# First edges' features from two rounded parts of h's rows, one comparison for both one-hots, and a new order on VectorE

## The chip, the cores and the metric

One core of a Trainium2 chip runs the kernel. The metric is the device time of one execution in microseconds (us). TensorE (PE in the profile) multiplies, with its weight loads shown apart (PEld); VectorE is DVE, ScalarE is ACT, GpSimd is POOL, and SyncE (SP) issues most DMAs. Each engine works its own instruction stream in order and waits on semaphores for the others.

## The reference, cut to what matters

```python
h = relu(layernorm(x))                                    # x: 256 x 1024, float32
feat = concatenate([h[edge_src], h[edge_dst]], axis=1)    # 8448 edges
e_hh = relu(feat[:128] @ W_hh + b_hh)                     # the first 128 edges: weights 2048 x 1024
e_oo = relu(feat[128:768] @ W_oo + b_oo)                  # the next 640
e_ho = relu(feat[768:] @ W_ho + b_ho)                     # all others
logit = (concatenate([e_hh, e_oo, e_ho]) @ W_a + b_a)[:, 0]
alpha = softmax of logit over the edges with one edge_dst
z = segment_sum(alpha * h[edge_src], edge_dst)
out = x + concatenate([relu([h, z][:64] @ W_hn + b_hn), relu([h, z][64:] @ W_on + b_on)])
```

## The kernel before

Products in float32 are made of three rounded (fp32r) products. Each operand is split into a high part (a rounded copy, made by ACT) and a low part (the operand less its high part, made by DVE or POOL), and hi*hi, lo*hi and hi*lo are summed in PSUM. The weights come in chunks of 128 x 1024, numbered n: 0 to 7 are `OO_S` (W_oo's source half), 8 to 15 `OO_D`, 16 to 23 `HO_S`, 24 to 31 `HO_D`, and so on. A chunk n is loaded by SP into a ring of six buffers `w_raw`, which waits for the low part of chunk n-6; then `high_part(n)` on ACT and `low_part(n)` on DVE (some chunks on POOL, L388) split it, and `node_product` multiplies it with all 256 rows of h (transposed, also split).

A product with all nodes instead of all edges gives tables, from which an edge's row is picked with one-hot matrices. The first 128 edges are different: their features themselves are built and multiplied with W_hh (`hh_unit`). They come about as follows. `few_hots(t)` on DVE makes the two one-hot matrices of the edge tile t (t = 0 is the tile of the first 128 edges), one comparison for each end, with 256 node numbers; `few_transposes` on PE turns them and `few_transposed` on ACT takes them to SBUF as `fewT`. Then `edge_features` on PE multiplies h's rows (float32, unsplit) with the transposed one-hots of tile 0: 16 sets of 128 columns, two matmuls each, into PSUM banks 4 to 7. `edge_high` on ACT and `edge_low` on DVE split the result into `edgeT_hi` and `edgeT_lo`. PE waits for all four low parts (`edgeT_ready`) before it starts the product `OO_D`, which writes the same banks.

Meanwhile the other edges are sorted into buckets: `members`, `running_sums`, `buckets`, `places`, `slots` and `lots_group` on DVE, with the routes (L397 to L408) on POOL, which wait for `buckets` and for the bias's low part.

The order on each engine is written out by hand. In the stretch that matters:

- PE: `OO_S` chunks 0 to 7, with `ranks` after chunk 1, `few_transposes` after 4 and 5, `edge_features` after 6; then `OO_D`, then `HO_S`.
- DVE: the low parts of `OO_S` and `OO_D`, and between them the pieces named above, in the order that the diff shows. After `edge_low` come `low_part(OO_D + 2)`, `slots()`, and `low_part(OO_D + 3)`; then, up to `low_part(OO_D + 7)`, two `table_low` and two `lots_group`.
- POOL: after small set-up work, the comparison of the first tile's numbers with themselves (`equal`, `same`, L376 to L380), then the routes, then nothing until the sort has come through.

Of the kernel before, what the change touches and what calls it, by code (L numbers as in the profile page):

```python
# [5 lines left out]
ALU = mybir.AluOpType  # L6
ACT = mybir.ActivationFunctionType
AX = mybir.AxisListType
F32 = mybir.dt.float32
# [4 lines left out]
P = 128  # L14
# [11 lines left out]
def gnn_kernel(nc, x, src, dst, w_edge, b_edge, w_a, b_a, w_node, b_node, out, ids_wide, e_types, n_first):  # L26

    N, D = x.shape
    E = src.shape[0]
    NT = N // P  # L30
    KC = D // P
# [12 lines left out]
    with ctx:  # L44
# [102 lines left out]
        win_rows = table[:, :, :, :, :].rearrange("p a t i d -> p (a t i d)")  # L147
        DST, SRC = 0, 1
        out_sb = h_sb
# [16 lines left out]
        def z_tile(b, t):  # L166
# [6 lines left out]
        (ids_in, first_in, same_ready, idle_ready, small_one, small_in, bias_in, consts, bias_zero, bias_hi, bias_lo, dve_step, pool_step, ids_f, ids_T, ids_ready,  # L173
         var_ready, std_ready, norm_ready, h_ready, hT_done, hT_hi, hT_lo,
         second_done, hi_ready, lo_ready, lo_pool, chunk_used, tb_hi, tb_lo,
# [7 lines left out]
             "ids_in first_in same_ready idle_ready small_one small_in bias_in consts bias_zero bias_hi bias_lo dve_step pool_step ids_f ids_T ids_ready "  # L183
             "var_ready std_ready norm_ready h_ready hT_done hT_hi hT_lo "
             "second_done hi_ready lo_ready lo_pool chunk_used tb_hi tb_lo "
# [34 lines left out]
        def bc(a, shape, axis):  # L220
            v = a.rearrange("p (u n) -> p u n", u=1) if axis == 2 else a.rearrange("p (n u) -> p n u", u=1)
            return v.broadcast_to(shape)
# [26 lines left out]
        def lot_tiles(g):  # L249
            return slice(2 * g, min(2 * g + 2, ST))  # L250

        block = ctx.enter_context(nc.Block())
# [55 lines left out]
        def _(pool):  # L308
# [70 lines left out]
            own(ins)  # L379
            tt(same, equal[:, 0, :], equal[:, 1, :], ALU.mult).then_inc(same_ready, 1)  # L380
            pool.wait_ge(upto_ready, 1)
            pool.wait_ge(bias_lo, 1)
# [53 lines left out]
        def _(act):  # L436
# [34 lines left out]
            def h_high(k):  # L471
                act.wait_ge(hT_done, k + 1)
                nc.scalar.copy(h_hi[:, k, :], psum[:, 4 + k, :]).then_inc(hT_hi, 1)  # L473

            def edge_high():
                to = edgeT_hi.rearrange("p (k a) e -> p k (a e)", a=4)
                for k in range(4):
                    act.wait_ge(edgeT_done, k + 1)
                    nc.scalar.copy(to[:, k, :], psum[:, 4 + k, :]).then_inc(edgeT_hi_ready, 1)

# [4 lines left out]
            def few_transposed(first, upto):  # L485
                for t in range(first, upto):
                    act.wait_ge(few_tr_done, t + 1)
                    nc.scalar.copy(fewT[:, t, :, :].rearrange("p c e -> p (c e)"), psum[:, 4 + t % 4, :]).then_inc(fewT_ready, 1)
# [60 lines left out]
            high_part(OO_S + 6)  # L549
            high_part(OO_S + 7)  # L550
            few_transposed(0, 4)
            high_part(OO_D)
# [145 lines left out]
        def _(dve):  # L698
# [62 lines left out]
            def edge_low():  # L761
                to = edgeT_lo.rearrange("p (k a) e -> p k (a e)", a=4)
                high = edgeT_hi.rearrange("p (k a) e -> p k (a e)", a=4)
                for k in range(4):
                    dve.wait_ge(edgeT_hi_ready, k + 1)
                    nc.vector.tensor_tensor(to[:, k, :], psum[:, 4 + k, :], high[:, k, :].bitcast(F32),
                                            ALU.subtract).then_inc(edgeT_ready, 1)

            def few_hots(t):
                for a, end in ((DST, 1), (SRC, 0)):  # L770
                    to = few_hot[:, t - 1, a, :] if t else hh_hot[:, a, :]
                    ins = nc.vector.tensor_scalar(to, iota_row[:, :], ids[:, end, t:t + 1], None, ALU.is_equal)
                ins.then_inc(few_hot_ready, 1)

# [151 lines left out]
            low_part(OO_S + 7)  # L926
            buckets()
            low_part(OO_D)
            places()
            bias_low()  # L930
            low_part(OO_D + 1)
            edge_low()
            low_part(OO_D + 2)
            slots()
# [115 lines left out]
        def _(pe):  # L1050
# [122 lines left out]
            def edge_features():  # L1173
                pe.wait_ge(fewT_ready, FEW)
                for j in range(2 * KC):
                    of_dst, k = j // KC, j % KC
                    for t in range(NT):
                        ins = nc.tensor.matmul(psum[:, 4 + j // 4, (j % 4) * P:(j % 4 + 1) * P],  # L1178
                                               h_sb[:, t, k * P:(k + 1) * P], fewT[:, 0, 2 * (1 - of_dst) + t, :].bitcast(F32),
                                               start=(t == 0), stop=(t == NT - 1), skip_group_check=True)  # L1180
                    if j % 4 == 3:
                        ins.then_inc(edgeT_done, 1)
# [30 lines left out]
            def ids_across():  # L1213
                pe.wait_ge(bucketed_ready, 1)
                for i, a in enumerate((1, 0)):
                    ins = nc.tensor.transpose(p_ids[:, i * P:(i + 1) * P], bucketed[:, a, :], ident[:, :])
                ins.then_inc(ids_done, 1)
# [193 lines left out]
```

## Time and profile before

| | |
|---|---|
| median of 3 runs | 335.29 us (333.97 to 335.36) |
| profiled execution, its time | 334.07 us |
| profiled execution, its span | 332.3 us |
| PE busy | 317.2 us (95% of the span) |
| DVE busy | 256.7 us (77%) |
| ACT busy | 193.5 us (58%) |
| POOL busy | 212.0 us (64%) |
| granted TensorE clock, mean | 0.998 |

The span runs from the first to the last instruction that the profiler recorded; the execution's time has 1.8 us more around it. Busy times overlap between engines. A row of the timeline gives start, duration, engine, source line, operation, what it writes and reads, and how many instructions were merged; in brackets stands the idle time before it and who ended it. An instruction's duration includes the time in which it is held up after it was issued, and neighbours overlap by about 0.08 us.

### The profile page before, as it was taken

How to read it: one execution, taken by the hardware profiler on the slowest of the kernel's cores; microseconds unless marked ns; L12 is line 12 of the kernel's file. 1: busy time of each engine (PE TensorE's matmuls, PEld its weight loads, DVE VectorE, ACT ScalarE, POOL GpSimd, SP SyncE). 2: the span in 40 equal slices, each digit the busy share in tenths (PEclk: the TensorE clock that was granted, in tenths of full speed). 3: DMA queues.
4: the chain of work that ended last, by engine and by line, in shares of the span. 5: the costliest groups of instructions: out<-in, count | busy, mean ns of one | idle time of the engine just before them, and what ended most of it. 6: DMA issues, size and time to landing. Idle time of an engine off the chain costs nothing.

```text
span 332.3 us, 4912 instructions
## 1 busy us (share of the span) xinstructions
PE 317.2 (95%) x1543; PEld 259.5 (78%) x1543; DVE 256.7 (77%) x352; ACT 193.5 (58%) x336; POOL 212.0 (64%) x269
## 2 busy tenths in 40 slices
PE   7899999999999999999999999999978899999994
PEld 5678988788888878778788787877866688888883
DVE  5799889958752559948778878878899779935696
ACT  2945463352211229878788777777867585552821
POOL 3774398200019223997999999979983069995550
PEclk9999999999999999999999999999999999999999
DMA  7876323363231332765544543433332015676444
GB/s 281 296 280 231 124 82 126 126 192 126 101 110 56 122 124 78 264 223 179 175 139 138 170 158 118 164 122 107 95 115 70 2 63 189 235 269 247 154 172 126
DMA packets 20668, 51.11 MB, mean 154 GB/s; under 512 B 2293, under 2 KB 7364, under 8 KB 20644
## 3 DMA queue, kind: packets, MB, share of 16 engines
q1 hardware_dynamic: 20154, 50.08, 44.0%
q0 software_dynamic: 400, 0.68, 0.9%
q8 instruction: 14, 0.23, 0.3%
q14 instruction: 10, 0.08, 0.1%
q10 hardware_dynamic: 90, 0.04, 0.0%
HBM read 49.70 MB, written 1.09 MB: 153 GB/s over the span
## 4 chain that ended last, share of the span: by engine, by line
PE 79%; DVE 13%; ACT 4%; issue 2%; DMA 1%; ACTq 0%; DVEq 0%
PE psum L1074 54%; PE psum L1277 19%; DVE psum L793 5%; PE psum L1178 2%; PE psum L1354 2%; DVE table L789 1%; DVE w_lo L745 1%; DMA pairs<-in_x 1%; DVE scratch L892 1%; DVE scratch L893 1%; PE psum L1325 1%; DVE parts L712 1%; DVE nfT_lo L759 1%; ACT h_sb L446 1%; ACT table L507 1%
## 5 line engine op out<-in xcount | busy, mean ns | idle before, releaser
L793 DVE SCALAR_TENSOR_TENSOR psum<-psum,wa_row 128x1024 f32<-128x1024 f32 (+1 forms) x82 | 98.6, 1227 | 35.0 <-PE psum L1277 21.4
L1277 PE MATMUL psum<-table,hotT 128*128 x300 | 88.1, 418 | 6.0 <-DVE psum L793 4.6
L461 ACT CAST w_hi<-w_raw 128x1024 fp32r<-128x1024 f32 x52 | 54.0, 1050 | 30.2 <-PE psum L1074 29.2
L388 POOL TENSOR_TENSOR w_lo<-w_raw,w_hi 128x1024 fp32r<-128x1024 f32 x21 | 54.2, 2589 | 25.6 <-ACT w_hi L461 25.6
L415 POOL TENSOR_SCALAR scratch<-iota_win,bucketed 128x64 f32<-128x64 f32 x75 | 35.7, 476 | 47.4 <-ACT bucketed L518 37.7
L1277 PEld LDWEIGHTS psum<-table,hotT 128*128 128x128 f32 x300 | 51.4, 189 | 15.5 <-issue 8.6
L1074 PE MATMUL psum<-w_hi,nfT_hi 128*128 128x512 f32 x176 | 56.9, 397 | 1.0 <-ACT nfT_hi L473 0.5
L1074 PE MATMUL psum<-w_lo,nfT_hi 128*128 128x512 f32 x176 | 55.9, 391 | 0.1
L1074 PE MATMUL psum<-w_hi,nfT_lo 128*128 128x512 f32 x156 | 49.7, 391 | 0.0
L745 DVE TENSOR_TENSOR w_lo<-w_raw,w_hi 128x1024 fp32r<-128x1024 f32 x31 | 39.4, 1277 | 3.7 <-ACT w_hi L461 3.3
L620 ACT ACTIVATE scratch<-scratch,logit 128x64 f32<-128x64 f32 x75 | 25.9, 345 | 23.3 <-DVE psum L793 20.2
L1074 PEld LDWEIGHTS psum<-w_hi,nfT_hi 128*128 128x128 f32 x176 | 32.2, 188 | 8.9 <-POOL w_lo L388 1.3
L1074 PEld LDWEIGHTS psum<-w_lo,nfT_hi 128*128 128x128 f32 x176 | 33.0, 188 | 7.6 <-DVE w_lo L745 0.5
L1074 PEld LDWEIGHTS psum<-scratch 128*128 128x128 f32 (+1 forms) x210 | 32.1, 163 | 8.6 <-issue 2.3
L388 POOL TENSOR_TENSOR few<-w_raw,few 128x1024 fp32r<-128x1024 f32 x14 | 37.6, 2695 | 0.0
L416 POOL TENSOR_SCALAR scratch<-iota_win,bucketed 128x64 f32<-128x64 f32 x75 | 34.9, 465 | 0.0
L1074 PEld LDWEIGHTS psum<-w_hi,nfT_lo 128*128 128x128 f32 x156 | 29.2, 188 | 6.6 <-DVE nfT_lo L759 0.3
L612 ACT ACTIVATE hotT<-pairs 128x256 fp32r<-128x256 bf16 x75 | 30.5, 408 | 2.2 <-PE psum L1277 1.7
L1074 PE MATMUL psum<-scratch 128*128 128x64 f32 (+1 forms) x210 | 29.8, 243 | 0.7 <-ACT scratch L620 0.7
L604 ACT ACTIVATE pairs<-pairs,minus_no 128x512 bf16<-128x512 bf16 (+1 forms) x38 | 26.7, 704 | 3.4 <-DMA pairs<-ids_wide 3.4
L388 POOL TENSOR_TENSOR table<-w_raw,table 128x1024 fp32r<-128x1024 f32 x7 | 18.1, 2616 | 15.4 <-ACT table L461 15.4
L1074 PE MATMUL psum<-few,nfT_hi 128*128 128x512 f32 x76 | 22.2, 398 | 0.0
(206 smaller groups left out, 436.0 us busy)
## 6 DMA issues: line engine op xcount, KB each, us to landing
w_raw<-in_L_gnn_W_oo SPq DMA_DIRECT2D x16, 512.0 KB, 4.8
w_raw<-in_L_gnn_W_ho SPq DMA_DIRECT2D x16, 512.0 KB, 3.3
w_raw<-in_L_gnn_W_hh SPq DMA_DIRECT2D x16, 512.0 KB, 3.9
w_raw<-in_L_gnn_W_hn SPq DMA_DIRECT2D x16, 512.0 KB, 3.3
w_raw<-in_L_gnn_W_on SPq DMA_DIRECT2D x16, 512.0 KB, 3.3
pairs<-ids_wide SPq DMA_DIRECT2D x37, 128.0 KB, 3.4
pairs<-in_x SPq DMA_DIRECT2D x2, 512.0 KB, 3.6
w_raw<-in_x SPq DMA_DIRECT2D x2, 512.0 KB, 4.8
```

The lines of the kernel that those rows point to most:

```text
L388: tt(slot_of(n)[1], w_raw[:, n % RAW, :], slot_of(n)[0].bitcast(F32), ALU.subtract).then_inc(lo_pool, 1)
L415: ts(added[:, q, 1, :], iota_win[:, :], bucketed[:, 1, t:t + 1], None, ALU.is_equal)
L416: ts(src_hot[:, q, :], iota_win[:, :], bucketed[:, 0, t:t + 1], None, ALU.is_equal).then_inc(hot_ready, 1)
L461: nc.scalar.copy(slot_of(n)[0], w_raw[:, n % RAW, :]).then_inc(hi_ready, 1)
L604: nc.scalar.activation(lot, lot, ACT.Abs, bias=minus_no[:, 0:1]).then_inc(lot_apart, 1)
L612: nc.scalar.activation(hotT[:, t % 3, :, :].rearrange("p a e -> p (a e)"), lot_ids[t // 2 % 4][:, t % 2 * 2 * P:(t % 2 + 1) * 2 * P], ACT. ...
L620: nc.scalar.activation(added[:, q, 0, :], added[:, q, 1, :], ACT.Copy, scale=logit[:, q:q + 1]).then_inc(scaled_ready, 1)
L745: nc.vector.tensor_tensor(slot_of(n)[1], w_raw[:, n % RAW, :], slot_of(n)[0].bitcast(F32), ALU.subtract).then_inc(lo_ready, 1)
L793: return nc.vector.scalar_tensor_tensor(out=z, in0=z, scalar=0.0, in1=w, op0=ALU.max, op1=ALU.mult, accum_out=to)
L1074: return nc.tensor.matmul(to, left, right, start=start, stop=stop, skip_group_check=True)
L1178: ins = nc.tensor.matmul(psum[:, 4 + j // 4, (j % 4) * P:(j % 4 + 1) * P], h_sb[:, t, k * P:(k + 1) * P], fewT[:, 0, 2 * (1 - of_dst) + t, ...
L1277: ins = nc.tensor.matmul(pz[b][:, h * BANK:(h + 1) * BANK], hotT[:, t % 3, a, :], win_rows[:, h * BANK:][:, bass.ds(at, BANK)], start=(a = ...
```

## The change

Three things are changed.

1. The rows of h are split once more, untransposed: `row_high(t)` on ACT (two copies of 128 x 1024, rounded, right after `high_part(OO_S + 7)`) and a loop of two subtractions of 128 x 1024 on POOL, right after `same` and ahead of the wait for `buckets`. The parts, `rows_hl`, lie in a half of `table` that is not yet in use. `edge_features` multiplies both parts with the one-hots of both ends at once: 8 sets of 256 columns, four fp32r matmuls each. PE now also waits for both low parts of the rows (`rows_lo`). The order of the columns in PSUM changes with it, and `edge_high` and `edge_low` read a bank through a rearranged view; there are still four of each, of 512 columns.
2. `few_hots(t)` makes both one-hots in one `tensor_tensor` comparison of 512 elements, in place of two `tensor_scalar` of 256. `SRC` and `DST` change their numbers for it (0 and 1, as the ids lie).
3. On DVE `buckets` and `places` move. Before: `low_part(OO_S + 7)`, `buckets`, `low_part(OO_D)`, `places`, `bias_low`, `low_part(OO_D + 1)`, `edge_low`. After: `low_part(OO_S + 7)`, `low_part(OO_D)`, `bias_low`, `low_part(OO_D + 1)`, `buckets`, `edge_low`, `places`.

```diff
-        DST, SRC = 0, 1
+        SRC, DST = 0, 1
+
+        rows_hl = table[:, 1, :, :, :]
...
+        def edge_bank(b):
+            return psum[:, 4 + b, :].rearrange("p (k a e) -> p a k e", k=2, a=2)
+
+        def edge_part(to, b):
+            return to.rearrange("p (a k) e -> p a k e", a=2)[:, :, 2 * b:2 * b + 2, :]
...
             tt(same, equal[:, 0, :], equal[:, 1, :], ALU.mult).then_inc(same_ready, 1)
+            for t in range(NT):
+                pool.wait_ge(rows_hi, t + 1)
+                tt(rows_hl[:, t, 1, :], h_sb[:, t, :], rows_hl[:, t, 0, :].bitcast(F32), ALU.subtract).then_inc(rows_lo, 1)
             pool.wait_ge(upto_ready, 1)
...
+            def row_high(t):
+                nc.scalar.copy(rows_hl[:, t, 0, :], h_sb[:, t, :]).then_inc(rows_hi, 1)
+
             def edge_high():
-                to = edgeT_hi.rearrange("p (k a) e -> p k (a e)", a=4)
-                for k in range(4):
-                    act.wait_ge(edgeT_done, k + 1)
-                    nc.scalar.copy(to[:, k, :], psum[:, 4 + k, :]).then_inc(edgeT_hi_ready, 1)
+                for b in range(4):
+                    act.wait_ge(edgeT_done, b + 1)
+                    nc.scalar.copy(edge_part(edgeT_hi, b), edge_bank(b)).then_inc(edgeT_hi_ready, 1)
...
             high_part(OO_S + 7)
+            row_high(0)
+            row_high(1)
             few_transposed(0, 4)
...
             def few_hots(t):
-                for a, end in ((DST, 1), (SRC, 0)):
-                    to = few_hot[:, t - 1, a, :] if t else hh_hot[:, a, :]
-                    ins = nc.vector.tensor_scalar(to, iota_row[:, :], ids[:, end, t:t + 1], None, ALU.is_equal)
-                ins.then_inc(few_hot_ready, 1)
+                nc.vector.tensor_tensor(few_hot[:, t - 1, :, :] if t else hh_hot[:, :, :], bc(iota_row[:, :], [P, 2, N], 2),
+                                        bc(ids[:, :, t], [P, 2, N], 1), ALU.is_equal).then_inc(few_hot_ready, 1)
...
             low_part(OO_S + 7)
-            buckets()
             low_part(OO_D)
-            places()
             bias_low()
             low_part(OO_D + 1)
+            buckets()
             edge_low()
+            places()
             low_part(OO_D + 2)
...
             def edge_features():
                 pe.wait_ge(fewT_ready, FEW)
-                for j in range(2 * KC):
-                    of_dst, k = j // KC, j % KC
-                    for t in range(NT):
-                        ins = nc.tensor.matmul(psum[:, 4 + j // 4, (j % 4) * P:(j % 4 + 1) * P],
-                                               h_sb[:, t, k * P:(k + 1) * P], fewT[:, 0, 2 * (1 - of_dst) + t, :].bitcast(F32),
-                                               start=(t == 0), stop=(t == NT - 1), skip_group_check=True)
-                    if j % 4 == 3:
+                pe.wait_ge(rows_lo, NT)
+                ends_of = fewT[:, 0, :, :].rearrange("p (a c) e -> p c a e", a=2)
+                for k in range(KC):
+                    for i in range(2 * NT):
+                        t, part = divmod(i, 2)
+                        ins = mm(psum[:, 4 + k // 2, k % 2 * N:(k % 2 + 1) * N].rearrange("p (a e) -> p a e", a=2),
+                                 rows_hl[:, t, part, k * P:(k + 1) * P], ends_of[:, t, :, :], start=(i == 0), stop=(i == 2 * NT - 1))
+                    if k % 2:
                         ins.then_inc(edgeT_done, 1)
```

## Rows read from the trace of the kernel before

**Rows 1.** The page: busy time, share of the span, instructions

```profile
PE 317.2 (95%) x1543; PEld 259.5 (78%) x1543; DVE 256.7 (77%) x352; ACT 193.5 (58%) x336; POOL 212.0 (64%) x269
```

**Rows 2.** The chain that ended last, 15 to 75 us: start, us, what

```profile
35.66 7.14 PE psum L1178 x64
```

**Rows 3.** Timeline of PE around the edges' features and OO_D's last chunk

```profile
35.49 7.30 PE L1178 MATMUL psum<-few,h_sb 128*128 128x128 f32 x64
42.55 0.71 PE L1074 MATMUL psum<-w_hi,nfT_hi 128*128 128x512 f32 x2
...
45.37 0.63 PE L1074 MATMUL psum<-bias_hl,pick 128*128 128x512 f32 x2
...
64.95 0.61 PE L1074 MATMUL psum<-w_hi,nfT_lo 128*128 128x512 f32 x2
65.55 0.73 PE L1074 MATMUL psum<-w_hi,nfT_hi 128*128 128x512 f32 x2
```

**Rows 4.** Timeline of DVE: the low parts of OO_D's chunks 3 and 7

```profile
51.80 1.29 DVE L745 TENSOR_TENSOR w_lo<-w_raw,w_hi 128x1024 fp32r<-128x1024 f32 x1
...
64.28 1.22 DVE L745 TENSOR_TENSOR w_lo<-w_raw,w_hi 128x1024 fp32r<-128x1024 f32 x1
```

**Rows 5.** Waits of the weight loads on PE, 40 to 70 us

```profile
PEld psum L1074 <- DVE w_lo L745: 0.4, 1, 0.4
```

**Rows 6.** Timeline of PE: the first scatter products, fp32r, 256 columns

```profile
107.08 0.40 PE L1074 MATMUL psum<-few_scaled,few 128*128 128x256 f32 x2
...
108.51 3.89 PE L1074 MATMUL psum<-table,few 128*128 128x512 f32 x16
```

**Rows 7.** Timeline of DVE, 17.5 to 44.5 us

```profile
17.56 1.27 DVE L759 TENSOR_TENSOR nfT_lo<-psum,nfT_hi 128x512 fp32r<-128x512 f32 x2
18.76 1.23 DVE L745 TENSOR_TENSOR w_lo<-w_raw,w_hi 128x1024 fp32r<-128x1024 f32 x1
19.92 0.60 DVE L772 TENSOR_SCALAR hh_hot<-iota_row,ids 128x256 fp32r<-128x256 f32 x2
...
20.97 1.21 DVE L745 TENSOR_TENSOR w_lo<-w_raw,w_hi 128x1024 fp32r<-128x1024 f32 x1
...
25.93 1.35 DVE L772 TENSOR_SCALAR few<-iota_row,ids 128x256 fp32r<-128x256 f32 x4
27.20 1.21 DVE L745 TENSOR_TENSOR w_lo<-w_raw,w_hi 128x1024 fp32r<-128x1024 f32 x1
28.33 1.48 DVE L772 TENSOR_SCALAR few<-iota_row,ids 128x256 fp32r<-128x256 f32 x4
29.73 1.21 DVE L745 TENSOR_TENSOR w_lo<-w_raw,w_hi 128x1024 fp32r<-128x1024 f32 x1
...
39.27 1.30 DVE L766 TENSOR_TENSOR nfT_lo<-psum,nfT_hi 128x512 fp32r<-128x512 f32 x2
...
44.40 1.23 DVE L745 TENSOR_TENSOR w_lo<-w_raw,w_hi 128x1024 fp32r<-128x1024 f32 x1 [0.25 <-ACT w_hi L461]
```

**Rows 8.** Timeline of ACT: the transposed one-hots of tiles 0 to 3

```profile
28.40 2.06 ACT L488 CAST few<-psum 128x512 fp32r<-128x512 f32 x4 [1.91 <-PE psum L1169]
```

**Rows 9.** Timeline of POOL: set-up's end, then a late stretch

```profile
28.93 0.46 POOL L380 TENSOR_TENSOR pairs<-pairs 128x128 f32<-128x128 f32 x1
...
143.54 7.11 POOL L388 TENSOR_TENSOR w_lo<-w_raw,w_hi 128x1024 fp32r<-128x1024 f32 x3
```

**Rows 10.** Timelines of POOL and of DVE, 132 to 139 us

```profile
132.70 2.87 POOL L388 TENSOR_TENSOR w_lo<-w_raw,w_hi 128x1024 fp32r<-128x1024 f32 x1 [1.70 <-ACT w_hi L461]
...
133.24 2.89 DVE L892 TENSOR_TENSOR scratch<-pairs,scratch 128x512 f32<-128x512 f32 x1
136.16 2.78 DVE L893 SCALAR_TENSOR_TENSOR scratch<-scratch,ba_col 128x512 f32<-128x512 f32 x1
```

**Rows 11.** Timeline of POOL: one step of the routes

```profile
44.66 2.29 POOL L397 TENSOR_SCALAR pairs<-iota_row,by_bucket 1x75 f32<-1x75 f32 x1
```

**Rows 12.** Who waited for whom: us in total, times, longest

```profile
POOL scratch L415 <- ACT bucketed L518: 37.7, 1, 37.7
```

More of the change, by code:

```diff
@@ L173, in gnn_kernel @@
         (ids_in, first_in, same_ready, idle_ready, small_one, small_in, bias_in, consts, bias_zero, bias_hi, bias_lo, dve_step, pool_step, ids_f, ids_T, ids_ready,
-         var_ready, std_ready, norm_ready, h_ready, hT_done, hT_hi, hT_lo,
+         var_ready, std_ready, norm_ready, h_ready, rows_hi, rows_lo, hT_done, hT_hi, hT_lo,
          second_done, hi_ready, lo_ready, lo_pool, chunk_used, tb_hi, tb_lo,
@@ L183, in gnn_kernel @@
              "ids_in first_in same_ready idle_ready small_one small_in bias_in consts bias_zero bias_hi bias_lo dve_step pool_step ids_f ids_T ids_ready "
-             "var_ready std_ready norm_ready h_ready hT_done hT_hi hT_lo "
+             "var_ready std_ready norm_ready h_ready rows_hi rows_lo hT_done hT_hi hT_lo "
              "second_done hi_ready lo_ready lo_pool chunk_used tb_hi tb_lo "
@@ L761, in edge_low @@
             def edge_low():
[L762 to L766, printed above, removed]
+                for b in range(4):
+                    dve.wait_ge(edgeT_hi_ready, b + 1)
+                    nc.vector.tensor_tensor(edge_part(edgeT_lo, b), edge_bank(b), edge_part(edgeT_hi, b).bitcast(F32),
                                             ALU.subtract).then_inc(edgeT_ready, 1)
             def few_hots(t):
-                for a, end in ((DST, 1), (SRC, 0)):
-                    to = few_hot[:, t - 1, a, :] if t else hh_hot[:, a, :]
-                    ins = nc.vector.tensor_scalar(to, iota_row[:, :], ids[:, end, t:t + 1], None, ALU.is_equal)
-                ins.then_inc(few_hot_ready, 1)
+                nc.vector.tensor_tensor(few_hot[:, t - 1, :, :] if t else hh_hot[:, :, :], bc(iota_row[:, :], [P, 2, N], 2),
+                                        bc(ids[:, :, t], [P, 2, N], 1), ALU.is_equal).then_inc(few_hot_ready, 1)
             def bias_low():
@@ L1214, in ids_across @@
                 pe.wait_ge(bucketed_ready, 1)
-                for i, a in enumerate((1, 0)):
+                for i, a in enumerate((SRC, DST)):
                     ins = nc.tensor.transpose(p_ids[:, i * P:(i + 1) * P], bucketed[:, a, :], ident[:, :])
```

## The prediction

> **What bounds the kernel now.** I read the page first, then the chain of waits, then the timeline of each engine from 10 to 75 us. The page says that PE is busy for 95% of the span [rows 1], and the chain of waits runs over PE from 20 us on, with the edges' features as a piece of 7.14 us in it, from 35.66 [rows 2]. So at first sight every microsecond that PE is spared comes off the end.
>
> The timelines of PE and DVE show a second engine right beside it. PE starts the last pair of products of `OO_D`'s chunk 6 at 64.95 us, and pairs follow each other every 0.45 us, so chunk 7 could start at 65.40; it starts at 65.55 [rows 3]. The low part of that chunk, on DVE, runs from 64.28 to 65.50 [rows 4], and the weight loads did wait for it [rows 5]. DVE works without a pause from 44.40 us to that point. So at 65.5 us PE is held by DVE, by a hair (0.15 us), and the chunks before are ready early by little: `low_part(OO_D + 3)` ends at 53.09 [rows 4], and PE comes to it at 45.37 + 9.15 = 54.5 (two biases and three chunks, 20 pairs of 0.4535 us [rows 3]). What PE gains before 65 us is therefore worth no more than what DVE gains up to `low_part(OO_D + 7)`. The change has to be costed on DVE, and PE's own gain is only a condition.
>
> **PE's part.** Before, the features take from 35.49 to 42.55 us, 7.06 us [rows 3]. After, 32 rounded products of 256 columns; twelve such in a row take 108.51 - 107.08 = 1.43 us, 0.119 each [rows 6]; 32 take 3.8 us. PE saves 3.25 us there and could start `OO_D` at 42.1 in place of 45.37, if the low parts of the features were there. The new wait of PE, for `rows_lo`, has `edge_features`, chunk 7 and all of `OO_D` queued behind it.
>
> **ACT's part.** Two more copies of 128 x 1024, at a spacing of 0.95 us, 1.9 us in all. They fall where ACT sat idle for 1.91 us before `few_transposed` [rows 8]: it would end them at about 28.4, where it starts the next instruction now. I cost them at nothing; PE's transposes are the cover, and without it the price would be up to 1.9 us on `fewT`, which PE needs only at 35.5, so still nothing.
>
> **DVE's part, step by step,** up to the start of `low_part(OO_D + 2)`, which is at 44.40 now and carries all later low parts with it:
>
> - The wait for the features goes. The four subtractions of `edge_low` stretch with the waits for ACT from 39.27 to 44.40, 5.13 us; back to back such a one takes 0.60 (1.20 for two from 17.56 to 18.76), 2.4 us in all [rows 7]. DVE gains 2.7 us, since in the new order it comes to `edge_low` when PE and ACT are through.
> - The comparisons. Six of 512 elements with two inputs; the nearest rows are those subtractions of 512 elements, 0.60 each, so 3.6 us. The twelve of today take 1.05, 1.27 and 1.40 us in three groups, 3.72 us [rows 7]: a gain of 0.1. From both sides: 0 if they were as slow as now, +0.5 against the undisturbed group of 1.05 for four.
> - Moving `buckets` and `places` changes no sum: both are still ahead of `low_part(OO_D + 2)`. It only decides whether `edge_low` comes before them.
> - POOL's two subtractions of 128 x 1024. Such a one takes 2.37 us (7.11 for three) [rows 9]. By themselves they would run from 29.4 (the end of `same`) to 34.1, ahead of PE's 35.5. But DVE and POOL exclude each other when both read SBUF in this way. At 132.70 POOL's subtraction is issued while DVE's runs, and takes 2.87 us in place of 2.37 to 2.41; DVE's next, of 512 elements, is issued at 133.24 and takes 2.89 us where 0.6 is its size, and the one behind it 2.78 [rows 10]. They end when POOL's ends, plus 0.6. The one that comes second waits for all of the first. From 26 us to `edge_low` DVE has nothing but such instructions, without an idle moment. So the two subtractions cost DVE 2 x 2.37 = 4.7 us, wherever between them they fall. Bounds: 0 (POOL's work fits into gaps) to 4.7.
> - POOL's small instructions before them (two of `equal`, one of `same`, 0.46 us [rows 9]) meet comparisons that now read two tensors. Up to 3 x 0.46 = 1.4 us, at least 0; I take 1.1, since DVE is always busy.
> - The routes on POOL wait for `buckets`, now at about 42.6 us instead of 38. Their steps of one partition will fall beside other parts of `slots`. In the trace such a step waits for two of DVE's (2.29 us [rows 11]) rather than the other way, so I take -0.2, between -1.0 and +0.5. Nobody waits for the routes until much later, and POOL sits idle for 37.7 us behind them [rows 12].
>
> The sum: -2.7 - 0.1 + 4.7 + 1.1 - 0.2 = +2.8 us. DVE starts `low_part(OO_D + 2)` at about 47.4, ends `low_part(OO_D + 3)` at about 56.1 instead of 53.1 and `low_part(OO_D + 7)` at about 68.3 instead of 65.5.
>
> **What PE sees of it.** The features take 3.8 us and chunk 7 follows, to 42 or 43 us; then PE waits for `edge_low`, to about 45, so `OO_D` starts where it does today. It then waits for `low_part(OO_D + 3)`, from about 54.2 to 56, and at the last chunk again; that chunk starts near 68.4, +2.8 us. After this DVE and PE are shifted alike, the ring of SP and ACT (which wait for low parts and used chunks) too, and I find nothing on the way to the end that goes by another clock: the shift stays. From its own 334.07 us the profiled execution would go to 336.9; the median lies 1.2 us above that execution, so I forecast 335.3 + 2.8 = 338.1 us.
>
> The Trainium skill, page "SBUF — State Buffer", section "Who interferes with whom", states the lock as an exclusive one, in which the later of the two blocks fully; by that rule, too, every one of POOL's new instructions would be added to DVE's time, and rows 10 agree. The page "VectorE: DVE Perf Modes", section "The perf-mode tier table (the rule you actually need)", speaks against the merged comparison: a float32 `tensor_scalar` in SBUF runs at twice the rate of a `tensor_tensor`. By its formula, (58 + 512) / 0.96 = 594 ns against 2 x (58 + 128) / 0.96 = 388 ns, an estimate from that page, six pairs would cost 1.2 us more than now. Rows 7 show 0.525 us for two of today's, so much of that gain isn't there; by the page my sum would be +4.1.
>
> **The rivals.**
>
> *Gain kept* (0.14). POOL's subtractions fit beside DVE, and the sum is -2.7 - 0.1 = -2.8, capped by PE's own 3.25: 332.5 us. For it: a step of POOL has waited for two of DVE's without holding them up [rows 11], and DVE's order was cleared of its waits. Against: [rows 10], for the very same form of instruction, and that DVE has no idle time left. It decides if POOL's two cost DVE less than about 1.1 us.
>
> *A draw* (0.19). About half of POOL's time is absorbed: one subtraction falls into small pauses (`buckets` is nine small dependent instructions), or `slots`, which the routes now meet with short steps, gets its 1.0 us back. -2.8 + 2.4 + 0.5 is 0.1: 335.4 us.
>
> *DVE held up* (0.60). The forecast, with its own range from +1.7 to +4.0: 337.0 to 339.3 us.
>
> *POOL starved* (0.07). DVE keeps the port between instructions without a wait, as in [rows 11], and the second subtraction only ends at about 42 us. PE then waits 6 us at `edge_features`, ends them near 46, and `edge_low` and all behind it come 2.2 us later still: +5, 340.3 us. Against it: in [rows 10] POOL got in between DVE's instructions each time.
>
> **How the numbers follow.** About 0.5% (1.7 us) is what a measurement of this kernel can tell from no change. Faster: 0.14. The same: 0.19. Slower: 0.60 + 0.07 = 0.67. The range reaches from the lower half of the draw to beyond the forecast's upper end: 334.3 to 340.0, leaving out the kept gain and half of the starved case.
>
> **What would show it.** Right: the features on PE in about 3.8 us; on POOL two instructions of L388's form from 29 to 36 us with 3 us or more each; beside them DVE's low parts of 3 us or more in place of 1.22, or comparisons so long; DVE without idle time up to `low_part(OO_D + 7)`, which ends near 68.3; PE waiting 2 us ahead of `OO_D` and again at its chunks 3 and 7. Wrong: low parts of 1.2 us all through, `edge_low` done by 42, and `OO_D` starting near 42.5. It would also be wrong if the new products of 256 columns took 0.2 us each, or if the granted clock fell in PE's pauses: then it is slower than I say.

## The result and the profile after

The changed kernel is slower: 336.9 us median of 15 executions (335.02 to 338.46) against 335.2 of 15 of the kernel before; the ratio is 1.0061, with a 95% interval of 1.0045 to 1.0078, or +2.0 us (1.5 to 2.6) on 335.2. Forecast was +2.8 us, 338.1, in a range of 334.3 to 340.0. The profiled execution is one of the quickest: 335.02 us, a span of 333.3, granted clock 0.997, and so only 0.95 us above the profiled one of before. That the median lies 1.9 us above it turns out to be a part of the answer.

PE's timeline of the changed kernel, where [rows 3] stood:

```profile
35.08 0.61 PE L1086 MATMUL psum<-w_hi,nfT_lo 128*128 128x512 f32 x2
37.23 3.98 PE L1086 MATMUL psum<-few,table 128*128 128x256 f32 x32 [1.53 <-POOL table L392]
41.04 0.63 PE L1086 MATMUL psum<-w_hi,nfT_hi 128*128 128x512 f32 x2
...
44.38 0.73 PE L1086 MATMUL psum<-bias_hl,pick 128*128 128x512 f32 x2 [0.43 <-DVE nfT_lo L780]
...
62.65 0.73 PE L1086 MATMUL psum<-w_hi,nfT_hi 128*128 128x512 f32 x2 [0.69 <-DVE w_lo L761]
...
66.77 0.73 PE L1086 MATMUL psum<-w_hi,nfT_hi 128*128 128x512 f32 x2 [1.10 <-DVE w_lo L761]
```

The 32 products take 41.04 - 37.23 = 3.81 us, as [rows 6] gave, and `OO_D` starts 1.0 us earlier than before, at 44.38. But each bracket is a pause that wasn't there: for POOL ahead of the features, then for DVE three times. `OO_D`'s last chunk starts at 66.77, not at 65.55: 1.22 us late.

DVE and POOL of the changed kernel, where [rows 7] and [rows 9] stood:

```profile
29.34 0.77 DVE L784 TENSOR_TENSOR few<-iota_row,ids 128x512 fp32r<-128x512 f32 x1
30.03 4.83 DVE L761 TENSOR_TENSOR w_lo<-w_raw,w_hi 128x1024 fp32r<-128x1024 f32 x2
34.90 3.27 DVE L789 TENSOR_TENSOR bias_hl<-pairs,bias_hl 5x1024 fp32r<-5x1024 f32 x1
38.20 1.23 DVE L761 TENSOR_TENSOR w_lo<-w_raw,w_hi 128x1024 fp32r<-128x1024 f32 x1
...
46.70 1.23 DVE L761 TENSOR_TENSOR w_lo<-w_raw,w_hi 128x1024 fp32r<-128x1024 f32 x1
...
51.02 0.19 DVE L823 TENSOR_SCALAR pos<-pos 128x60 f32<-128x60 f32 x1
...
51.97 1.23 DVE L761 TENSOR_TENSOR w_lo<-w_raw,w_hi 128x1024 fp32r<-128x1024 f32 x1
...
54.25 1.93 DVE L761 TENSOR_TENSOR w_lo<-w_raw,w_hi 128x1024 fp32r<-128x1024 f32 x1
...
65.45 1.27 DVE L761 TENSOR_TENSOR w_lo<-w_raw,w_hi 128x1024 fp32r<-128x1024 f32 x1
```

```profile
30.39 6.69 POOL L392 TENSOR_TENSOR table<-h_sb,table 128x1024 fp32r<-128x1024 f32 x2
```

POOL's two subtractions take 3.3 us each, since each waits for one of DVE's. DVE's three instructions beside them (two low parts and the bias's, which works on five partitions only) take from 30.03 to 38.20, 8.17 us; with 1.13 to 1.25 each they are 3.5 us. So the hold costs DVE 4.6 us. `low_part(OO_D + 2)` starts at 46.70, 2.3 us later than in [rows 7].

ACT's copies stand where its idle time was, and `few_transposed` starts at 28.44 instead of 28.40 [rows 8]:

```profile
26.44 2.00 ACT L488 CAST table<-h_sb 128x1024 fp32r<-128x1024 f32 x2
```

PE's 1.53 us pause ahead of the features costs nothing in this profile: DVE only comes to `edge_low` at 41.84, and from there on it is DVE's end of it that PE waits for. Behind `OO_D` PE's waits are nearly the same in the two profiles (the largest difference is 1.1 us for `hotT` before and 0.6 after).

### The profile page after: what moved, and what is told of

It is laid out like the page before. It is cut to its first block, busy times and chain, and to the rows that moved or that the text cites. A ratio compares the mean times of both kernels' runs of the same rounds, so it can differ in the third digit from the quotient of the medians.

```text
span 333.3 us, 4847 instructions
## 1 busy us (share of the span) xinstructions
PE 315.0 (95%) x1511; PEld 256.2 (77%) x1511; DVE 260.3 (78%) x346; ACT 195.3 (59%) x338; POOL 224.8 (67%) x271
## 4 chain that ended last, share of the span: by engine, by line
PE 66%; DVE 24%; ACT 4%; issue 2%; POOL 2%; DMA 1%; ACTq 0%; DVEq 0%
PE psum L1086 44%; PE psum L1290 19%; DVE w_lo L761 5%; DVE psum L805 5%; PE psum L1367 2%; POOL table L392 2%; DVE table L801 1%; DVE few L784 1%; DMA pairs<-in_x 1%; DVE scratch L904 1%; DVE scratch L905 1%; PE psum L1338 1%; DVE parts L728 1%; DVE nfT_lo L780 1%; DVE nfT_lo L775 1%
## 5 line engine op out<-in xcount | busy, mean ns | idle before, releaser
L427 POOL TENSOR_SCALAR scratch<-iota_win,bucketed 128x64 f32<-128x64 f32 x75 | 35.1, 469 | 39.6 <-ACT bucketed L532 30.3
L761 DVE TENSOR_TENSOR w_lo<-w_raw,w_hi 128x1024 fp32r<-128x1024 f32 x31 | 42.7, 1386 | 3.3 <-ACT w_hi L473 3.0
L428 POOL TENSOR_SCALAR scratch<-iota_win,bucketed 128x64 f32<-128x64 f32 x75 | 34.3, 457 | 0.0
```

The source lines that it names most:

```text
L427: ts(added[:, q, 1, :], iota_win[:, :], bucketed[:, 1, t:t + 1], None, ALU.is_equal)
L428: ts(src_hot[:, q, :], iota_win[:, :], bucketed[:, 0, t:t + 1], None, ALU.is_equal).then_inc(hot_ready, 1)
L761: nc.vector.tensor_tensor(slot_of(n)[1], w_raw[:, n % RAW, :], slot_of(n)[0].bitcast(F32), ALU.subtract).then_inc(lo_ready, 1)
```

## The experiments

There are twelve runs in four groups (e1 and v1 to v3; v4, v6, e2 and e3; a1, v7 and v8; e9), each group timed beside the kernel before. Where runs of different groups are compared, it is their ratios to the kernel before that are subtracted. "Clock below 0.996" counts the executions whose mean granted TensorE clock was below that. For the kernel before it is 14 of 35, 7 of 20, 4 of 17 and 12 of 17 in the four groups.

| run | median, us | ratio to before (95%) | clock below 0.996 |
|---|---|---|---|
| changed kernel | 336.9 | 1.0061 (1.0045 to 1.0078) | 12 of 15 |
| e1, no subtraction on POOL | 333.5 | 0.9965 (0.9947 to 0.9983) | 4 of 12 |
| v1, the subtractions on DVE | 333.9 | 0.9976 (0.9957 to 0.9995) | 5 of 12 |
| v2, lots later | 335.9 | 1.0014 (0.9992 to 1.0035) | 8 of 12 |
| v3, kernel before, lots later | 334.4 | 0.9986 (0.9969 to 1.0004) | 5 of 12 |
| v4, v1 and lots later | 332.7 | 0.9929 (0.9907 to 0.9950) | 3 of 6 |
| v6, v4 and routes later | 331.3 | 0.9891 (0.9870 to 0.9911) | 1 of 6 |
| e2, two comparisons | 335.8 | 1.0032 (1.0012 to 1.0052) | 8 of 12 |
| e3, old order on DVE | 337.9 | 1.0077 (1.0043 to 1.0110) | 8 of 9 |
| a1, changed kernel again | 337.3 | 1.0085 (1.0062 to 1.0108) | 6 of 6 |
| v8, kernel before, lots and routes later | 334.2 | 0.9995 (0.9979 to 1.0012) | 4 of 12 |
| v7, v6 and two comparisons | 331.6 | 0.9909 (0.9885 to 0.9933) | 3 of 6 |
| e9, subtractions ahead of the first numbers | 335.3 | 1.0012 (0.9994 to 1.0030) | 6 of 12 |

### e1: POOL's subtractions taken out

```diff
-            for t in range(NT):
-                pool.wait_ge(rows_hi, t + 1)
-                tt(rows_hl[:, t, 1, :], h_sb[:, t, :], ...).then_inc(rows_lo, 1)
...
-                pe.wait_ge(rows_lo, NT)
+                pe.wait_ge(rows_hi, NT)
...
-                                 rows_hl[:, t, part, k * P:(k + 1) * P], ...
+                                 rows_hl[:, t, 0, k * P:(k + 1) * P], ...
```

> The changed kernel without POOL's two subtractions of h's rows: the four products of each set read the high part twice, so the rows' low part is left out of the first edges' features, and PE does the same work. Theory (POOL's subtractions hold up VectorE): VectorE is spared up to 2 x 2.3 us ahead of low_part(OO_D+2), which starts at 46.70 in the changed kernel; it would start near 43, held then by the features, and the last low part of OO_D ends 2 to 4 us earlier than 66.7. Time 2 to 3.5 us below the changed kernel's, that is from 0 to 1.5 us below the kernel before. Rival (the loss comes from PE's wait for rows_lo, 1.5 us, and its clock): that low part starts within 0.5 us of 46.7, and the time falls by 1 us at most.

Measured: 0.9965, which is 3.2 us below the changed kernel (1.0061 - 0.9965 of 334.5). DVE:

```profile
29.96 1.21 DVE L758 TENSOR_TENSOR w_lo<-w_raw,w_hi 128x1024 fp32r<-128x1024 f32 x1
31.35 1.23 DVE L758 TENSOR_TENSOR w_lo<-w_raw,w_hi 128x1024 fp32r<-128x1024 f32 x1 [0.17 <-ACT w_hi L470]
...
44.24 1.23 DVE L758 TENSOR_TENSOR w_lo<-w_raw,w_hi 128x1024 fp32r<-128x1024 f32 x1
```

The low parts are back at 1.2 us, and `low_part(OO_D + 2)` starts at 44.24, 2.5 us earlier, not 3.7 ("near 43"). The hold of 4.6 us is gone, but DVE now waits 2.1 us for ACT (0.17 for `w_hi` and 1.91 for the bias's high part), a wait that the hold had covered. PE starts the features at 35.40 without a pause. The theory held, the rival fell. This run also shows that without POOL's part the change would be a gain, of 0.35%; v1 shows it with the low part kept.

### v1: the same subtractions, on DVE

```diff
             few_hots(5)
+            row_low(0)
+            row_low(1)
             low_part(OO_S + 7)
```

`row_low(t)` is the subtraction that POOL made: h's rows less their high part, 128 x 1024. The loop on POOL is taken out.

> The changed kernel with the two subtractions of h's rows on VectorE (2 x 1.13 us) instead of POOL, between few_hots(5) and low_part(OO_S+7). Theory: VectorE pays 2.3 us for them itself where POOL's cost it 4.5, so low_part(OO_D+2) starts about 2.2 us earlier than 46.70, near 44.5, and PE's features start at 35.5 with no wait. Time 1 to 2 us below the changed kernel, about that of the kernel before. Rival (POOL's work was mostly hidden): VectorE is 2.3 us later than in the changed kernel, and the time is 1 to 2 us above it.

Measured: 0.9976, 2.8 us below the changed kernel, more than expected. DVE does both in 2.37 us, with all of the change's work kept:

```profile
29.81 2.44 DVE L786 TENSOR_TENSOR table<-h_sb,table 128x1024 fp32r<-128x1024 f32 x2
32.18 2.71 DVE L758 TENSOR_TENSOR w_lo<-w_raw,w_hi 128x1024 fp32r<-128x1024 f32 x2
...
44.66 1.23 DVE L758 TENSOR_TENSOR w_lo<-w_raw,w_hi 128x1024 fp32r<-128x1024 f32 x1
```

`low_part(OO_D + 2)` starts 2.0 us earlier than in the changed kernel, and only 0.4 us later than in e1, since most of the 2.37 us fill the wait for ACT that e1 has. Work that was given to POOL to spare DVE held DVE up for 4.6 us, twice what it takes DVE to do it.

### v2 and v3: the lots behind the last low part of OO_D

```diff
             low_part(OO_D + 5)
-            lots_group(0)
             low_part(OO_D + 6)
-            lots_group(1)
             low_part(OO_D + 7)
+            lots_group(0)
+            lots_group(1)
```

> The changed kernel with lots_group(0) and (1), 2.8 us each, moved behind low_part(OO_D+7). Theory (PE is held by VectorE's chain of low parts in OO_D): PE's waits of 0.7 and 1.1 us at the last two chunks of OO_D go, the last chunk starts near 65.0 instead of 66.8, and the time is 1.5 to 2 us below the changed kernel, near the kernel before or 1 us under it. Rival (the loss lies elsewhere, or the moved groups are then late for the product HO_S): no change in time, or slower.

> The kernel before with the same move of lots_group(0) and (1). Theory: PE waits there for only 0.15 us, so the time stays within 0.3 us of the kernel before; the order of the lots alone is worth nothing. Rival (that order is good by itself): 1 us or more faster.

Measured: v2 at 1.0014, 1.6 us below the changed kernel; v3 at 0.9986, 0.5 us below the kernel before, with no change inside its interval. So the order of the lots is worth little or nothing where PE is the bound, and 1.6 us where DVE is. It confirms that PE is held by DVE's chain of low parts in the changed kernel: in v2's profile the waits at the last two chunks are gone. But the last chunk starts at 67.51 there, not near 65.0, since PE's pause ahead of the features was 3.12 us in place of 1.53, and the clock fell behind it. That is why the changed kernel was profiled a second time, a1; with the same pause its last chunk starts at 69.20, so the moved lots are worth some 1.6 us there too.

### v4, v6, v8 and v7: both obstacles away, then the routes

v4 is v1 with the lots moved as in v2. v6 is v4 with one more wait on POOL, ahead of the routes; v8 has the two moves of v6 on the kernel before; v7 is v6 with two comparisons of 256 again, as in e2.

```diff
             pool.wait_ge(consts, 10)
+            pool.wait_ge(lots_ready, 2)
```

> The changed kernel with both: h's rows' low parts on VectorE, and lots_group(0) and (1) behind low_part(OO_D+7). Theory (two things were in the way, POOL's hold on VectorE and VectorE's chain in OO_D, and with both gone PE's gain of 3.2 us arrives): OO_D starts near 42.4, no wait of PE at its chunks, the last chunk near 62.5 instead of 65.55 in the kernel before; 2 to 3 us (0.6 to 0.9%) below the kernel before. Rival (gains are given back later, at the product HO_S or behind it): the last chunk is early, but the time is within 1 us of the kernel before.

> The run before this one (rows on VectorE, lots later), and POOL's routes wait for the second lots_group too, so that they don't meet VectorE's chain of OO_D. Theory: that chain has slack by then, so the time stays within 0.5 us of the run before this one, while low_part(OO_D+4) falls from 1.9 to 1.2 us. Rival (the routes hold VectorE up where it counts): 1 us or more faster; or, if the routes are now late for the sort, slower.

> The kernel before with the lots' groups later and the routes later, the same two moves as in the fastest run so far, without the change. Theory: PE is the bound up to OO_D there, so the moves alone are worth nothing: within 0.5 us of the kernel before. Rival (the moves themselves are what gains): 1.5 us or more faster.

> The fastest run so far (rows on VectorE, lots and routes later) with two comparisons of 256 elements in place of the merged one. Theory: VectorE comes to the features' low parts some 0.3 us earlier, where PE waits 0.2 us for it: 0 to 0.4 us faster than that run. Rival: VectorE has slack everywhere now; no difference.

Measured: v4 0.9929 (-2.4 us against the kernel before), v6 0.9891 (-3.6 us), v8 0.9995. v4 came as expected (`OO_D` at 42.53, its last chunk at 62.69), and its rival, that the gain would be given back later, fell. For v6 the theory fell and the first rival held: delaying the routes is worth 1.3 us more by the ratios, and 1.0 if only executions with a clock of 0.996 or more are compared (331.2 against 332.2, five and three of them). In v4's profile the routes met DVE at `low_part(OO_D + 4)`, and PE started `HO_S` 0.7 us late, waiting for DVE; v6 has neither. Where the rest of v6's gain lies was not traced. First v4 on PE and DVE, then v6 on DVE:

```profile
66.10 0.73 PE L1090 MATMUL psum<-w_hi,nfT_hi 128*128 128x512 f32 x2 [0.53 <-DVE w_lo L758]
```

```profile
52.38 1.94 DVE L758 TENSOR_TENSOR w_lo<-w_raw,w_hi 128x1024 fp32r<-128x1024 f32 x1
```

```profile
52.54 1.22 DVE L759 TENSOR_TENSOR w_lo<-w_raw,w_hi 128x1024 fp32r<-128x1024 f32 x1
```

v8 shows that the two moves alone are worth nothing, so v6's gain is that of the new features' products, about the 3.25 us that PE was to be spared. v6 is 5.7 us faster than the changed kernel. v7 (0.9909) can't be told from it; in its profile PE's wait ahead of `OO_D`, 0.21 us in v6, is gone, as expected.

### e2: two comparisons of 256 elements

```diff
-                nc.vector.tensor_tensor(..., bc(iota_row[:, :], [P, 2, N], 2), bc(ids[:, :, t], [P, 2, N], 1), ALU.is_equal)
+                for a in (DST, SRC):
...
+                    ins = nc.vector.tensor_scalar(to, iota_row[:, :], ids[:, a, t:t + 1], None, ALU.is_equal)
```

> The changed kernel with the one-hots made by two comparisons of 256 elements again. Theory: the merged comparison is worth little; VectorE's start of low_part(OO_D+2) moves by 0.5 us at most from 46.70, earlier if anything, and the time by 0.7 us at most. By the twice higher rate of the one-input form it would be 1.2 us earlier.

Measured: 1.0032, 1.0 us below the changed kernel (the intervals meet, at 1.0045 and 1.0052), more than the 0.7 allowed. On DVE `low_part(OO_D + 2)` starts at 46.46, only 0.24 earlier, as expected, and PE's last chunk at 66.53, 0.24 earlier too. Where the rest comes from isn't shown. One candidate is that POOL gets through sooner in this profile,

```profile
26.84 2.27 POOL L387 TENSOR_SCALAR pairs<-pairs,ids 128x128 f32<-128x128 f32 x2
...
29.61 4.87 POOL L392 TENSOR_TENSOR table<-h_sb,table 128x1024 fp32r<-128x1024 f32 x2
```

so its subtractions end at 34.5 instead of 37.1 and PE has no pause ahead of the features; it waits 1.81 us ahead of `OO_D` instead, and no fall of the clock follows. Against it: 8 of the 12 executions have a low clock all the same, and those with a high one (334.9, four of them) are below the changed kernel's too (335.35). In the undisturbed pairs two comparisons of 256 take 0.526 us from start to start of the first and the third, and the merged one 0.60, which is 0.45 us for six merged. By the Trainium skill's rule of a twice higher rate for the one-input form ("VectorE: DVE Perf Modes", "The perf-mode tier table (the rule you actually need)") DVE would have been 1.2 us earlier; the trace bears out less than half of it.

### e3: the old order on DVE

```diff
+            buckets()
             low_part(OO_D)
+            places()
             bias_low()
             low_part(OO_D + 1)
-            buckets()
             edge_low()
-            places()
```

> The changed kernel with VectorE's old order (buckets ahead of low_part(OO_D), places ahead of the bias's low part). Theory: VectorE's sum is the same, so low_part(OO_D+2) starts within 0.7 us of 46.70, but edge_low ends just before it, and OO_D starts near 46.9 instead of 44.4, with no wait at its chunk 3; the last chunk starts within 0.7 us of 66.8; the time is 0 to 1.5 us above the changed kernel, the more the oftener the clock falls in PE's longer pause. Rival (the new order is what costs): the time falls to that of the kernel before.

Measured: 1.0077, 0.5 us above the changed kernel, the intervals overlapping. `low_part(OO_D + 2)` starts at 47.02, `OO_D` at 47.15:

```profile
47.15 0.72 PE L1086 MATMUL psum<-bias_hl,pick 128*128 128x512 f32 x2 [3.71 <-DVE nfT_lo L780]
```

The new order is not what costs; it shortens PE's pause. Behind this one of 3.71 us the clock falls, and so the last chunk starts at 68.86, 2.1 us later than expected, though DVE's last low part is ready at 67.1. The hold is here too, on instructions that are nearly nothing: the first two of `buckets`, of 16 elements, take 0.17 us each where POOL is idle and 2.3 beside its subtractions:

```profile
31.90 2.37 DVE L842 TENSOR_TENSOR by_bucket<-scratch,by_bucket 128x16 f32<-128x16 f32 x1
34.30 2.32 DVE L843 TENSOR_TENSOR by_bucket<-scratch,by_bucket 128x16 f32<-128x16 f32 x1
```

A table by stretches of e3 (length, busy time of each engine, granted clock, DMA share, GB/s):

```profile
48.00:50.00 2.00, 2.00 (x7) 1.61 (x6) 1.97 (x3) 0.00 (x0) 2.00 (x2) 0.61 0.41 88
50.00:52.00 2.00, 2.00 (x6) 1.53 (x5) 1.88 (x4) 0.00 (x0) 2.00 (x6) 0.54 0.49 180
```

### a1: the changed kernel again

> The changed kernel as it is, once more, for a second profile. In the first one the last chunk of OO_D came 1.2 us later than before, while the medians differ by 1.7 us. Theory: PE's pause ahead of the features varies (it hangs on which of POOL's and VectorE's instructions comes first), and in executions with the longer pause the granted clock falls for a few us; this shows as a granted clock of 0.995 or less in more of its executions than of the kernel before, with 1.5 to 2 us more in each. Rival: the clock has nothing to do with it; executions at 0.997 or more are then as slow as the others.

Measured: 1.0085, all six executions with a clock below 0.996. The profiled one took 337.55 us. POOL, PE, and the stretches behind:

```profile
28.52 0.52 POOL L385 CAST pairs<-pairs 128x256 f32<-128x256 int32 x1 [3.65 <-DMA pairs<-in_dst]
...
33.12 5.69 POOL L392 TENSOR_TENSOR table<-h_sb,table 128x1024 fp32r<-128x1024 f32 x2
```

```profile
38.96 5.53 PE L1086 MATMUL psum<-few,table 128*128 128x256 f32 x32 [3.12 <-POOL table L392]
...
69.20 0.73 PE L1086 MATMUL psum<-w_hi,nfT_hi 128*128 128x512 f32 x2 [0.91 <-DVE w_lo L761]
```

```profile
40.00:42.00 2.00, 2.00 (x12) 2.00 (x11) 1.74 (x8) 0.61 (x2) 0.00 (x0) 0.50 0.56 160
42.00:44.00 2.00, 2.00 (x14) 2.00 (x14) 1.45 (x3) 0.97 (x2) 1.68 (x4) 0.67 0.27 107
```

The numbers of the first edges land at 28.5 here and at 25.8 in the first profile. Of these 2.7 us, 1.4 are POOL's own: it issues the second load at 23.25 instead of 21.85; the rest passes between issue and landing. POOL waits for the numbers, its subtractions end at 38.8 instead of 37.1, PE's pause is 3.12 us, and the granted clock is at 0.50 (1.2 of 2.4 GHz) from 40 to 42 us and on the way back after it; the features take 5.4 us instead of 3.8.

`OO_D` starts at 47.08, 1.7 us later than before, and now it is PE that is late: it comes there without a wait. But its last chunk starts at 69.20, 3.65 us later than before, and that is DVE again. PE waits for low parts at chunks 3, 6 and 7, and DVE starts the last low part at 67.93, 2.5 us later than in the first profile. Of these, 1.0 us comes through `edge_low`, which has to wait for the slowed features (3.44 us in place of 2.40), and 1.0 behind `low_part(OO_D + 2)`, where the routes now meet an instruction of `slots` and `low_part(OO_D + 3)`:

```profile
53.17 1.47 DVE L862 SCALAR_TENSOR_TENSOR keys<-keys,pos 128x60 bf16<-128x60 bf16 x1
54.67 1.87 DVE L761 TENSOR_TENSOR w_lo<-w_raw,w_hi 128x1024 fp32r<-128x1024 f32 x1
```

Over both sets of the changed kernel, the three executions at 0.996 or more have a median of 335.35 us, the 12 others of the first set 337.0. The kernel before has 334.1 and 335.2 in the group of e1 (21 and 14 executions), so it too has executions with a fall of the clock, for 1.1 us.

The profiles show a second place where the clock falls, which the change doesn't touch. Every profiled execution has a pause of PE of 1.64 to 1.66 us between 239 and 247 us. In ten of them no fall follows it; in v2, v4, v7 and e3 one does. From v7, PE and two stretches:

```profile
239.16 1.20 PE L1297 MATMUL psum<-table,hotT 128*128 x4 [1.66 <-DVE psum L810]
```

```profile
240.00:242.00 2.00, 2.00 (x9) 1.65 (x8) 1.69 (x5) 1.58 (x5) 1.38 (x4) 0.67 0.59 180
242.00:244.00 2.00, 2.00 (x9) 1.81 (x8) 1.29 (x2) 0.98 (x4) 2.00 (x2) 0.50 0.14 44
```

From there to the next pause v7 takes 8.6 us and v6, without the fall, 7.2. The late fall alone gives a mean clock of 0.994 (v4 and v7, which have no pause at the features), the early one alone 0.991 (a1), both together 0.987 (v2 and e3). So a mean below 0.996 doesn't say that PE had the long pause, and the kernel before may well lose its 1.1 us at the late place; none of its executions with a low clock was profiled.

### e9: the subtractions ahead of the first edges' numbers

```diff
+            for t in range(NT):
+                pool.wait_ge(rows_hi, t + 1)
+                tt(rows_hl[:, t, 1, :], h_sb[:, t, :], ...).then_inc(rows_lo, 1)
             pool.wait_ge(first_in, 32)
...
             tt(same, equal[:, 0, :], equal[:, 1, :], ALU.mult).then_inc(same_ready, 1)
-            for t in range(NT):
-                pool.wait_ge(rows_hi, t + 1)
-                tt(rows_hl[:, t, 1, :], h_sb[:, t, :], ...).then_inc(rows_lo, 1)
```

> The changed kernel with POOL's two subtractions moved ahead of its wait for the first tile's numbers (first_in), whose landing varies between 25.5 and 28.5 us. Theory (VectorE's loss is POOL's hold, 4.6 us wherever it falls; PE's pause and the clock's fall come from the late start of the subtractions): they start near 27.4 and end near 34.5, PE starts the features without a pause at 35.5 in every execution, executions with a granted clock under 0.996 are as frequent as with the kernel before, and VectorE's low_part(OO_D+2) still starts within 0.5 us of 46.7; the time is 1 to 1.5 us below the changed kernel, that is 0.5 to 1 us above the kernel before. Rival (PE's pause is nothing but a sign of VectorE's lateness): the time stays at that of the changed kernel.

Measured: 1.0012, 1.6 us below the changed kernel (a little more than expected); 6 of 12 with a low clock, where the kernel before had 12 of 17 in the same group. POOL's two run from 27.70 to 33.70, but they hold up `few_hots(4)` and `few_hots(5)`, 5.6 us in place of 1.2:

```profile
28.58 5.67 DVE L785 TENSOR_TENSOR few<-iota_row,ids 128x512 fp32r<-128x512 f32 x2
...
46.79 1.23 DVE L762 TENSOR_TENSOR w_lo<-w_raw,w_hi 128x1024 fp32r<-128x1024 f32 x1
```

DVE is as late as ever (46.79), wherever the subtractions fall. PE had no pause at the features, though one of 1.64 us at the transposes, which I had not foreseen, so that the features start at 37.52 and not at 35.5; no fall of the clock followed it in the profile. The last chunk starts at 66.87, as in the changed kernel's first profile. So the two parts come apart: VectorE's part stays (the four quickest executions at 335.0 to 335.2, where the kernel before has 334.1 to 334.5 in this group), and executions with a low clock are no longer more frequent than before.

## Why the prediction was right, and what was off

The sign, the mechanism and nearly the size were right: +2.8 forecast, +2.0 measured (1.5 to 2.6). That the forecast came so close is partly luck, as its terms show, with the trace of the changed kernel:

- *PE's gain of 3.25 us*: 7.06 - 3.81 = 3.25. Right. That it is only a condition was right too: it arrives in v6.
- *ACT at nothing*: right.
- *DVE's wait for the features goes, -2.7*: the four subtractions take 2.40 us, from 41.84 to 44.24: right.
- *POOL's hold, +4.7*: 4.6 measured in the first profile; e1 and v1 show that it is this and no other part of the change. e9 and e3 show it at other places.
- *Moving `buckets` and `places` changes no sum*: only with the hold there. e1 shows that without it DVE comes to `low_part(OO_D)` and to the bias too early and waits 2.1 us for ACT, so that `low_part(OO_D + 2)` starts 0.16 us earlier than before and not 2.8 (-2.7 - 0.1). Taking the hold away is worth 2.5 us there, not 4.6. In the changed kernel the hold covers that wait, which is why the sum came out; the -2.8 us of the kept gain would not have come on DVE.
- *Comparisons and POOL's small instructions, -0.1 and +1.1*: together +0.3. Between the starts of their neighbours the three groups of comparisons take 3.9 us in place of 3.72, and the low part between them 0.1 more. Both are mis-sized towards the worse: POOL waited for DVE more than the other way. `low_part(OO_D + 2)` was 2.3 us late, not 3.0.
- *The routes, -0.2*: two terms were hidden in one. From `low_part(OO_D + 2)` to `(OO_D + 3)` DVE takes 5.27 us instead of 7.40: the small instructions of `slots` take 0.2 us each, beside POOL's steps of one input, where they took up to 1.2. From there to `(OO_D + 7)` it takes 13.48 instead of 12.48, as the routes' two-input steps now fall on the low parts (1.93 us at 54.25). Net -1.1, where I had allowed -1.0 to +0.5. So DVE's last low part was 1.2 us late, not 2.8.
- *What PE sees*: waits at chunks 3 and 7 were forecast; they came at 6 and 7, and chunk 3 found its low part in time, for the reason just given.
- *The step that was missing*: PE's pause for `rows_lo` was costed at nothing in the sum. It is 1.5 us in one profile, where it costs nothing, and 3.1 in two, where the clock falls behind it. I had named both, as rivals of 0.07 and as a thing that would make it slower. Some 1.0 to 1.2 us of the 2.0 is DVE's chain: the first profile, e9, and the executions with a high clock (335.35 against 334.1, three of them). That the rest is the long pause and its clock is likely but not shown, since only two profiles have that pause at the features and a low mean clock has two sources. So the mechanism on DVE was right and gave 1.2 us at the last low part where 2.8 was forecast, and a thing outside the sum brought the total near it: the good match is luck to that extent.

The kept gain and the draw fell. In the first profile POOL and DVE take 3.3 us for each operation in turn, and DVE loses all of POOL's time. In a1 one part of POOL's work does fall into idle time of DVE, which waits 2.1 us for ACT there, and DVE has lost 0.3 us more at the end of `low_part(OO_D + 1)` all the same. The section of the Trainium skill on VectorE and GpSimd ("SBUF — State Buffer", "Who interferes with whom") has the two exclude each other, and the traces agree (3.3 us for each of POOL's in place of 2.4).

Open: whether the kernel before loses its 1.1 us at the late fall, and in what share of executions the changed kernel's long pause occurs; both would need more profiles than one for each run. Also open is why the same pause of 1.65 us near 243 us is followed by a fall in some executions and not in others.

## What to carry to other kernels

Before giving a two-input SBUF operation to GpSimd to spare VectorE, ask what VectorE is doing at the time: if it is busy with two-input SBUF operations itself, it pays GpSimd's whole duration (2.3 us here), however small its own operation is, and would have been through in half of it (1.2 us). A gain on the busiest engine is worth only as much as the slack of the engine that runs beside it: here PE's 3.25 us came through in full (-3.6 us) only when VectorE's chain had been cleared of what could wait, and the same clearing was worth nothing without the gain. When a hold is costed, ask too what the engine would wait for without it: here 2.1 of the 4.6 us only covered another wait. And a new wait on TensorE is to be costed twice, once for its length and once for the clock behind it, and for the latest landing of the DMA at its head, not for the one in the profile.

## What the runs showed of the hardware that I had not expected

- Pauses of TensorE of 3.1 us (v2, a1) and 3.7 us (e3) were followed by 2 us at a mean granted clock of 0.50 and 0.54 (the lower level is 1.2 GHz of 2.4) and some 2 us more on the way down or up; pauses of 1.5 (changed kernel), 1.6 (e9) and 1.8 us (e2) in the same part were followed by none. The pause of 3.1 us cost 1.6 us more in the products behind it.
- The length of the pause alone doesn't decide: one of 1.65 us between 239 and 247 us was followed by a fall to 0.50 in four profiles and by none in ten.
- VectorE's one-input instructions of 60 elements took 0.19 to 0.20 us beside GpSimd's one-input steps of 0.47 us, as long as with GpSimd idle (v8), and 0.49 to 1.18 us beside its two-input steps.
- An instruction of VectorE that works on 5 partitions waited for GpSimd's subtraction like any other (3.27 us, of which 1.2 are its own), and so did two of 16 elements (2.3 us in place of 0.17).
